# Reordered vector work in a four-layer graph network: z*h ahead of the tanh, gamma ahead of the deviation, and one more round in the first pass

**Trace summary.** The page is one execution under the profiler, slowest core; times in us unless marked ns, Lnnn a source line. Parts: engine busy times, 40 slices in busy tenths (PEclk is TensorE's granted clock), DMA queues, the critical chain, the costliest instruction groups (busy, mean ns, idle before and its releaser), DMA issues.

```text
span 4979.0 us, 54193 instructions
## 1 busy us (share of the span) xinstructions
PE 3919.7 (79%) x11433; PEld 1838.5 (37%) x11433; DVE 3140.6 (63%) x4618; ACT 2724.0 (55%) x4062; POOL 2490.7 (50%) x2768
## 2 busy tenths in 40 slices
PE   4989898897787777876878879978887778688531
PEld 2444444443333333323434334434333333244431
DVE  3766777676777777765767767756665556555431
ACT  2666666665656565663545556645555555555310
POOL 5243342426777666206746646444514343177376
PEclk9999999999898999988999999999998999899765
DMA  4221111112232322218946635433423333144331
GB/s 59 50 63 49 58 53 47 58 47 65 56 81 55 79 74 61 67 36 124 154 98 166 155 105 158 143 90 92 106 81 89 96 93 96 54 110 115 131 110 38
DMA packets 615154, 430.60 MB, mean 86 GB/s; under 512 B 428655, under 2 KB 431897, under 8 KB 614967
## 3 DMA queue, kind: packets, MB, share of 16 engines
q1 hardware_dynamic: 462473, 360.80, 24.4%
q0 software_dynamic: 76800, 64.99, 8.2%
q10 hardware_dynamic: 75714, 3.14, 1.6%
HBM read 252.30 MB, written 180.01 MB: 87 GB/s over the span
## 4 chain that ended last, share of the span: by engine, by line
PE 56%; issue 12%; ACT 11%; DVE 11%; POOL 8%; DMA 1%; SPq 1%; ACTq 0%; POOLq 0%; DVEq 0%
PE PA L497 22%; PE PB L488 14%; PE PB L497 6%; POOL rows L1667 5%; PE PA L529 4%; POOL out L1739 3%; ACT L727 2%; PE PB L482 2%; ACT R L736 1%; PE PA L474 1%; PE PA L467 1%; ACT R L738 1%; ACT Z L745 1%; ACT R L745 1%; DVE R L1070 1%
## 5 line engine op out<-in xcount | busy, mean ns | idle before, releaser
L1667 POOL DMA_INDIRECT rows<-table,gi x1000 | 981.6, 982 | 382.6 <-issue 280.5
L488 PE MATMUL PB<-R,mean_block 128*128 128x512 f32 x1726 | 908.2, 642 | 135.8 <-ACT R L736 122.1
L736 ACT ACTIVATE R<-PA,bcent 128x512 f32<-128x512 f32 x863 | 581.9, 686 | 676.7 <-PE PA L497 664.7
L738 ACT ACTIVATE R<-PB,eps 128x512 f32<-128x512 f32 x863 | 592.7, 687 | 343.5 <-PE PB L488 342.4
L1667 POOL DMA_INDIRECT rows<-in_x,gi x600 | 597.1, 995 | 212.7 <-issue 170.8
L1017 DVE SCALAR_TENSOR_TENSOR X<-PA,bcent,R 128x512 f32<-128x512 f32 x419 | 312.5, 750 | 566.1 <-ACT R L738 555.7
L497 PE MATMUL PA<-Y,wcentred 128*128 128x512 f32 x888 | 476.1, 637 | 117.7 <-DVE Y L1060 105.8
L488 PEld LDWEIGHTS PB<-R,mean_block 128*128 128x128 f32 x1726 | 294.8, 198 | 731.4 <-issue 557.6
L1017 DVE SCALAR_TENSOR_TENSOR Z<-PA,bcent,R 128x512 f32<-128x512 f32 x444 | 330.9, 745 | 285.0 <-ACT R L738 284.2
L1070 DVE SCALAR_TENSOR_TENSOR R<-PA,bias,R 128x512 f32<-128x512 f32 x296 | 219.5, 749 | 433.7 <-PE PA L529 263.4
L1619 POOL COPY gi<-src_slot 128x8 int32 (+1 forms) x125 | 28.4, 227 | 766.6 <-PE PA L474 312.9
(11 more groups left out here) (260 smaller groups left out, 7185.3 us busy)
## 6 DMA issues: line engine op xcount, KB each, us to landing
SAME<-same_d SPq DMA_DIRECT2D x175, 256.5 KB
table<-rows_o SPq DMA_DIRECT2D x150, 256.0 KB, 2.2
table<-rows_o SPq DMA_DIRECT2D x300, 128.0 KB, 2.7
X<-state SPq DMA_DIRECT2D x150, 256.0 KB
DEG<-inv_degree_d SPq DMA_DIRECT2D x100, 256.0 KB
rows<-in_x SPq DMA_DIRECT2D x98, 256.0 KB
out<-rows_o SPq DMA_DIRECT2D x98, 256.0 KB, 2.9
state<-X SPq DMA_DIRECT2D x75, 256.0 KB
```

Source lines behind the costliest of these rows:

```text
L488: mm(PB[b][:, :], mean_block[:, :], R[b][:, :], start=True, stop=True)\
L736: lambda b: fn(R[b][:, :], PA[b][:, :], ACT.Square, bias=bcent[:, c:c + 1]))
L738: lambda b: fn(R[b][:, :], PB[b][:, :], ACT.Abs_reciprocal_sqrt, bias=eps[:, :]))
L1667: g.indirect_dma_start(to[b][:, c * D:c * D + D], None, from_, column_of(gi[b], 8 * k + j))\
```

**Starting point.**

| | us |
|---|---|
| median of 3 runs (4983.01 to 4985.87) | 4984.36 |
| the profiled execution | 4980.74 |
| its span | 4979.0 |
| TensorE busy in the span | 3919.7 (79%) |
| VectorE busy | 3140.6 (63%) |
| ScalarE busy | 2724.0 (55%) |
| GpSimd busy | 2490.7 (50%) |

**Reference program.**

```python
x = _layernorm(x + L0(x))   # attention: softmax over a node's edges
x = _layernorm(x + L1(x))   # three SAGE layers, see below
x = _layernorm(x + L2(x))   # two rounds of messages, each with a GRU cell
x = _layernorm(x + L3(x))   # edge MLP, mean over a node's edges
# L1, layer i:
h = agg @ w_l[i] + b_l[i] + x @ w_r[i]
h = relu(layer_norm(h, gamma[i], beta[i]))
x = h + (x @ w_res + b_res if i == 0 else x)
# L2, GRU cell with state h and message a:
r, z = sigmoid(i_r + h_r), sigmoid(i_z + h_z)
n = tanh(i_n + r * h_n)
h = (1.0 - z) * n + z * h
```

**Patch.** Three edits and what they need.

1. **GRU** (edge and node streams): `z*h` is formed right behind the resets, ahead of the wait for the tanh; for gates 1 X is added to it there too. Behind the tanh stand `(z - 1) * n` and one subtraction. The instructions per tile are three for gates 0 and four for gates 1, as before.
2. **SAGE**: in the node stream `node_sage_layer` forms `(PA + bias) * gamma` as soon as the Square is done, ahead of the wait for `rstd`; then come `* rstd` and one instruction `max(Z, -beta) + kept`. What beta would have added is carried on in the biases of the later centrings (`shift`, `node_bcent`, made once in the setup by three one-column products and some small vector instructions). In the edge stream layer 0 folds b_res into beta and the maximum, which takes the place of L1054.
3. **First pass**: the node batches of src (`nodes_src`) yield between the turn and norm 0, as the edges of src do, so they have 10 rounds there; in the other passes they keep 9.

```diff
+    turned_ahead = lambda ph: ph in ("src", "nodes_src")
+    node_rounds_of = lambda ph: 10 if turned_ahead(NODES.get(ph, "")) else 9
...
-            n_edge, n_node = (ROUNDS[ph] - 1) * len(pairs) + 1, (ROUNDS["nodes"] - 1) * batches + bool(batches)
+            n_edge, n_node = (ROUNDS[ph] - 1) * len(pairs) + 1, (node_rounds_of(ph) - 1) * batches + bool(batches)
...
-                if not is_nodes(ph):
+                if turned_ahead(ph):
                     yield
                 product(ph, t, bs, PA, [(centre[:, :], X)], "centred0", ["x_in"])
...
             for i in range(2):
-                last = mm(PB[1][:, i * P:(i + 1) * P], brow_raw[:, i, :], ident[:, :], start=True, stop=True)
+                mm(PB[1][:, i * P:(i + 1) * P], brow_raw[:, i, :], ident[:, :], start=True, stop=True)
+            for i, n in enumerate(("wr1", "wr2", "wfc")):
+                last = mm(PB[1][:, 2 * P + i:2 * P + i + 1], wc[n], shift[:, i:i + 1], start=True, stop=True)
...
                     if i == 0:
-                        v.tensor_scalar(Z[b][:, :], Z[b][:, :], 0.0, bcol["bres"], ALU.max, ALU.add)\
-                            .then_inc(sem_of(ph, "relu"), per(ph))
-                        wait(dve, ph, "relu", t, b)
                         wait(dve, ph, "residual_mm", t, b)
-                        op = v.tensor_tensor(Y[b][:, :], PB[b][:, :], Z[b][:, :], ALU.add)
+                        op = v.scalar_tensor_tensor(Y[b][:, :], Z[b][:, :], bcol["bres"], PB[b][:, :], ALU.max, ALU.add)
...
+            def node_sage_layer(ph, t, bs, i):
+                l = 1 + i
+                for b in bs:
+                    wait(dve, ph, f"squared{l}", t, b)
+                    v.tensor_scalar(Z[b][:, :], PA[b][:, :], centre_bias(ph, l), bcol[f"g{i}"], ALU.add, ALU.mult)\
+                        .then_inc(sem_of(ph, "times_gamma"), per(ph))
+                for b in bs:
+                    wait(dve, ph, f"times_gamma{i}", t, b)
+                    wait(dve, ph, f"rstd{l}", t, b)
+                    v.tensor_tensor(Z[b][:, :], Z[b][:, :], R[b][:, :], ALU.mult).then_inc(sem_of(ph, "normed"), per(ph))
+                    wait(dve, ph, f"normed{l}", t, b)
+
+                    if i == 0:
+                        wait(dve, ph, "residual_mm", t, b)
+                    kept_part = PB if i == 0 else Y
+                    v.scalar_tensor_tensor(Y[b][:, :], Z[b][:, :], less_beta[:, i:i + 1], kept_part[b][:, :],
+                                           ALU.max, ALU.add).then_inc(sem_of(ph, "added"), per(ph))
...
                 for b in bs:
-                    wait(dve, ph, f"tanh{r}", t, b)
-                    v.tensor_tensor(tmp[b][:, :], st[b][:, :], R[b][:, :], ALU.subtract)\
-                        .then_inc(sem_of(ph, "diff"), per(ph))
-                for b in bs:
-                    wait(dve, ph, f"diff{r}", t, b)
-                    v.tensor_tensor(tmp[b][:, :], tmp[b][:, :], Z[b][:, :], ALU.mult)\
-                        .then_inc(sem_of(ph, "scaled"), per(ph))
-                for b in bs:
-                    wait(dve, ph, f"scaled{r}", t, b)
-                    v.tensor_tensor(Y[b][:, :], tmp[b][:, :], R[b][:, :], ALU.add)\
-                        .then_inc(sem_of(ph, "hidden"), per(ph))
+                    wait(dve, ph, f"sig_z{r}", t, b)
+                    v.tensor_tensor(tmp[b][:, :], st[b][:, :], Z[b][:, :], ALU.mult).then_inc(sem_of(ph, "held"), per(ph))
                 if r == 1:
                     for b in bs:
-                        wait(dve, ph, "hidden1", t, b)
-                        v.tensor_tensor(Y[b][:, :], Y[b][:, :], X[b][:, :], ALU.add)\
-                            .then_inc(sem_of(ph, "summed"), per(ph))
+                        wait(dve, ph, "held1", t, b)
+                        v.tensor_tensor(tmp[b][:, :], tmp[b][:, :], X[b][:, :], ALU.add)\
+                            .then_inc(sem_of(ph, "held_sum"), per(ph))
+
+                for b in bs:
+                    wait(dve, ph, f"tanh{r}", t, b)
+                    v.scalar_tensor_tensor(R[b][:, :], Z[b][:, :], 1.0, R[b][:, :], ALU.subtract, ALU.mult)\
+                        .then_inc(sem_of(ph, "let_in"), per(ph))
+                for b in bs:
+                    wait(dve, ph, "held0" if r == 0 else "held_sum", t, b)
+                    wait(dve, ph, f"let_in{r}", t, b)
+                    v.tensor_tensor(Y[b][:, :], tmp[b][:, :], R[b][:, :], ALU.subtract)\
+                        .then_inc(sem_of(ph, "hidden" if r == 0 else "summed"), per(ph))
```

More of the change, by code:

```diff
@@ L55, in build @@
     norm = lambda l: [f"{s}{l}" for s in ("centred", "squared", "variance", "rstd", "normed")]
-    sage = lambda i: norm(1 + i) + [f"scaled_norm{i}", f"added{i}"] + (["residual_mm", "relu"] if i == 0 else [])
+    sage = lambda i: norm(1 + i) + [f"scaled_norm{i}", f"added{i}"] + (["residual_mm"] if i == 0 else [])
+    node_sage = lambda i: norm(1 + i) + [f"times_gamma{i}", f"added{i}"] + (["residual_mm"] if i == 0 else [])
     gru = lambda r: [f"{s}{r}" for s in ("gate_r", "gate_z", "gate_n", "sig_r", "sig_z", "reset", "tanh",
-                                         "diff", "scaled", "hidden")]
+                                         "held", "let_in")] + (["hidden0"] if r == 0 else ["held_sum"])
     src_row = ["row_product", "row_squared", "row_variance", "row_rstd", "row_normed"]
     gru_in = lambda r: [f"{s}{r}" for s in ("gates_rz", "gate_n", "sig_low", "sig_r", "sig_z", "reset", "tanh",
-                                            "diff", "scaled", "hidden")]
+                                            "held", "let_in")] + (["hidden0"] if r == 0 else ["held_sum"])
     by_row = ["row_product", "row_centred", "row_squared", "row_variance", "row_rstd", "row_normed"]
@@ L65, in build @@
              + ["summed"] + norm(5))
+    node_chain = (["turned_in", "x_in"] + norm(0) + node_sage(0) + node_sage(1) + node_sage(2) + norm(4) + gru(0)
+                  + gru(1) + ["summed"] + norm(5))
     saves = sum((save(l) for l in range(1, 6)), [])
@@ L115, in build @@
             count[k] = base[ph, k] + turns[ph, k] * tiles
-    ROUNDS = {"src": 10, "d0": 9, "d1": 3, "d2": 3, "d3": 4, "d4": 4, "d5": 5, "d6a": 3, "d6b": 2, "nodes": 9}
+    ROUNDS = {"src": 10, "d0": 9, "d1": 3, "d2": 3, "d3": 4, "d4": 4, "d5": 5, "d6a": 3, "d6b": 2}
     SCANS = [("d0", 4)] + [(f"d{k}", 1) for k in (1, 2, 3)] + [("d4", 2), ("d5", 2), ("d6a", 1), ("d6b", 1)]
@@ L234, in build, with centre_bias @@
         NC = 8
+        shift = sb("shift", [P, 3])
+        less_beta = sb("less_beta", [P, 3])
+        node_bcent = sb("node_bcent", [P, 3])
         bcent = sb("bcent", [P, NC])
         b1col = sb("b1col", [P, 1])
+        beta_res = sb("beta_res", [P, 1])
         gate_b = sb("gate_b", [P, 4])
+        def centre_bias(ph, l):
+            return node_bcent[:, l - 2:l - 1] if is_nodes(ph) and l in (2, 3, 4) else bcent[:, norm_bias[l]:norm_bias[l] + 1]
         norm_bias = {0: 0, 1: 1, 2: 2, 3: 3, 4: 4, 5: 5, 6: 6, "6d": 7}
@@ L323, in take_turns @@
             for _, nodes, i in order:
-                stream, count, rounds = (node, n_node, ROUNDS["nodes"]) if nodes else (edge, n_edge, ROUNDS[ph])
+                stream, count, rounds = (node, n_node, node_rounds_of(ph)) if nodes else (edge, n_edge, ROUNDS[ph])
                 next(stream)
@@ L730, in _, with norm_of @@
             RSQRT, LOG_EXP, GATES = "abs_reciprocal_sqrt_and_small", "natural_log_exp_and_others", "sigmoid_and_others"
-            def norm_of(ph, t, bs, l, bias_id=None):
+            def norm_of(ph, t, bs, l):
                 need_tables(RSQRT)
-                c = norm_bias[l if bias_id is None else bias_id]
                 per_tile(ph, t, bs, f"squared{l}", [f"centred{l}"],
-                         lambda b: fn(R[b][:, :], PA[b][:, :], ACT.Square, bias=bcent[:, c:c + 1]))
+                         lambda b: fn(R[b][:, :], PA[b][:, :], ACT.Square, bias=centre_bias(ph, l)))
                 per_tile(ph, t, bs, f"rstd{l}", [f"variance{l}"],
```

26 lines of the change are left out of this document (18 added, 8 removed).

**After the run.** Run time stayed within half a per cent, down by 0.4%.

The changed kernel takes 4963.94 us (median of 5, 4957.62 to 4976.32) against 4984.36: ratio 0.996, interval 0.9948 to 0.9971, or 20.4 us less. The forecast was 4951, 33.5 less.

A forecast was written before the change was run, and what follows sets the result against it. TensorE was taken to bound src, TensorE or VectorE d0, GpSimd's gathers d2 (d1, d6a alike). Terms -7 -30 -22 +24 +1.5 = -33.5 from 4984.4 gave 4951 us; range 4868 to 4996, own case 4905 to 5000.

The forecast's parts named there:

- src, the mechanism: Src, mid step: counted from T, the end of the last gates' matmuls, the sage round starts at T+25.6, today 23.6 us.
- The new wait: TensorE in src: norm 5's centring waits on the GRU's last subtraction, 4 to 5 us twelve times.
- src, the size: Turn one round ahead in src: each of 12 batches loses 2 us, +24 us (bounds -59 to +48).
- the x_in wait: TensorE's wait in src for ScalarE's x_in copy: 58.4 us in 12 waits before, forecast near 40 us after.
- d0: Gamma ahead of the deviation in d0: 2.3 us saved per batch, 13 batches, -30 us (range -15 to -45).
- The price of a layer: Node tile, gamma edit: layer 1 or 2 costs VectorE the same as before; the instruction reading PSUM taken at 0.684 us.
- Tails: Ends of passes, last batch without edge work: 5 us each for d1 to d4, 2 for d0; -22 us (-8 to -34).
- the third rival: Saved waits are covered by ScalarE in d0 and by gathers in the tails; total near 4984 us; chance 0.12.
- d1 "unchanged": Sign that the forecast is right: d1, like d6b, keeps its length.
- GRU: z*h ahead of the tanh: 0.27 us off each of 26 edge pairs in d4 and d5, -7 us (0 to -14).
- The first: Rival: the turn covers x_in and norm 5's gap is filled, src loses 59 us; about 4872 us; chance 0.17.
- The second: Rival: the gap behind src's node gates costs more, eating all gains from 4.8 us per batch; 4999 to 5037; chance 0.13.

The follow-up runs named there:

- no_turn: The changed kernel without its third edit (node batches of src turn and centre in one round again): 4932.9 us, ratio 0.9889 to the kernel before.
- node_first: The changed kernel with each node round of src ahead of the edge round of the same index, turn still a round ahead: 4911.5 us, ratio 0.9854.
- after_pad: The changed kernel with 32 one-column clears on VectorE in the setup: 4960.8 us, ratio 0.9957.
- before_pad: The kernel before with 32 one-column clears on VectorE in the setup, nothing else: 5009.7 us, ratio 1.0045.
- turn_only: The kernel before with the third edit alone (node batches of src turn a round ahead of their centring): 5029.6 us, ratio 1.0089.
- gru_pad: The kernel before with the GRU edit and 32 one-column clears on VectorE in the setup: 4971.0 us, ratio 0.9974.

**Why the prediction was right or wrong, point by point.**

- **src, the mechanism.** Right almost line by line. With T = 517.84 + 1.72 = 519.6: norm 5's centring at T+6.3 (forecast 6.4), variance from T+9.8 (9.8), edge centring T+16.3, which ends at T+18.2 (17.9), the edge's variance T+20.3 (20.1); the sage round at T+25.9 (25.6); over the loop turn (T = 607.3) it starts behind the variance of 637.49, at T+32.0 (32.1). The new wait was forecast at 4 to 5 us twelve times and is 4.2, thirteen times. no_turn and node_first show that it is this gap that costs.
- **src, the size.** This is the term that was mis-sized: +24, and 31.0 is measured. I had the other two edits at nothing in src; without the turn they end it 2.4 us sooner, and the turn ahead takes that back. src itself is 29.4 longer, 2.24 us a batch where I had 2, by the centring of norm 5 (7.97 late in the first batch, 34.84 in the thirteenth), plus 2.5 that lie ahead of or behind these. So 24 + 2.9 + 2.5 + 2.4 = 31.8 us, which is what lies between src of no_turn and of the changed kernel. I also wrote that the x_in wait would stay near 40 us; my own walk had it at the loop turns alone, and 31.7 in 6 is what that gives.
- **d0.** -27.4 for -30, near, but partly by luck. Only 9.2 + 6.0 us of it are the two waits of the earlier trace rows; TensorE's busy time fell by 12 more (802.7 to 790.7 between the same marks), at a granted clock of 0.92 for 0.91. I had counted all of it as waits, and nearly all as gamma's. By the kernels with one edit, gamma's alone takes 2.0 us off the wait on the sage layers, where I had 1.9 a batch ahead of norm 4, and the GRU edit takes 10.7. What gamma's does take off is 9.9 us of TensorE's busy time and, most of the rest, its waits for ScalarE's Square (19.3 to 12.0) and for norm 4's X (12.5 to 8.3). The price of a layer missed as well. VectorE's groups by form in the changed kernel (count, busy us, mean ns, idle before):

```profile
L1093 DVE TENSOR_TENSOR Z<-Z,R 128x512 f32<-128x512 f32 x294 | 201.2, 684 | 14.4 <-ACT R L752 13.5
...
L1088 DVE TENSOR_SCALAR Z<-PA,node_bcent,bias 128x512 f32<-128x512 f32 x196 | 150.2, 801 | 44.3 <-ACT R L750 43.7
L1099 DVE SCALAR_TENSOR_TENSOR Y<-Z,less_beta,Y 128x512 f32<-128x512 f32 x196 | 147.4, 752 | 21.2 <-DVE Z L1093 0.9
```

  The instruction that reads PSUM takes 0.80 us where I took 0.684, and the one with -beta 0.75 where L1060 took 0.693. With 0.745 for today's first instruction (L1017), a tile's layer 1 or 2 costs VectorE 0.80 + 0.68 + 0.75 = 2.24 us, 2.01 before; I had them equal. By the Trainium skill, "VectorE: DVE Perf Modes", Why PSUM operands drop a tier, an fp32 instruction with a PSUM operand stays in the slowest mode. The trace agrees, 0.80 us against 0.57 from SBUF (L1049), but the row lies further up than the 0.684 of the forecast, which is an instruction with a constant where this one has two operands per partition.
- **Tails.** From norm 5 of a pass's last batch but one to that of its last: d1 74.3 us before, 68.9 after; d2 71.9 and 66.9; d4 92.0 and 86.5; d0 75.2 and 73.8. Forecast 5, 5, 5 and 2. d3's did not come: 75.9 and 75.3. Of GpSimd's 7.4 us in d2 1.3 are left. By these marks some 17.8 of the -22 are there, but they do not all reach the time: d1 to d4 together, where I had -20 from the tails and -3.5 from the GRU, are 8.8 us shorter in no_turn, 11.8 in after_pad and 1.5 longer in the changed kernel's profile. Where the rest went is not shown; tails that end on gathers, as in the third rival, would be one way.
- **d1 "unchanged".** Wrong: +11.1 in this profile and +4.8 in after_pad's. In this one it is TensorE's wait for gathered rows, 47.1 us in 7 before and now (TensorE's waits in d1 of the changed kernel)

```profile
PE PA L489 <- DMA rows<-table,gi: 58.1, 8, 22.5
```

  Seven of the eight kernels with gamma's edit have a longer d1, by 4.4 to 11.1 us, but so has before_pad, without any of the edits (+4.5); what it is stays open.
- **GRU.** The 0.27 us per pair is right in d4 (0.28). The -7 for d4 and d5, though, stood as if the rest of the time could not answer: alone the edit came out at +10, from the stands in d5 and a longer last stretch; with d5 alike it is worth 13 to 15, and 25 to 27 where gamma's edit is in, for a reason that is not shown. In d5 the wait on the gates did not fall at all (26.6 us in 7 before, 28.6 in 8 after); TensorE's busy time did (445.8 to 441.7).
- **The rivals.** The first fell: src is longer. It came half true in node_first, where 18.5 us of x_in stay saved. The second fell for the changed kernel (2.2 us a batch, 4.8 was its point), and in turn_only too, though that kernel is slower than before. The third fell in d0, which did not hide the gain; for the tails it stays open.

The sum: 31 in place of 24, and the other edits together 51.7 in place of 57.5, make 20 in place of 33.5. The 51.7 is nearer than its terms: in no_turn d1 to d4 gave 8.8 us of 23.5, d5 10.7 of 3.5, and the last stretch, which I had at nothing, took 6.0.

**What to carry to other kernels.**

When two streams are woven, a round that is added to one of them moves all its later rounds against the other: ask which long piece of the other stream covered each chain of short dependent steps, and whether it still stands there. Read the gap first, then move the order by one; here that was worth 52 us where the edit itself had lost 31. And before an edit of a few us is judged by its time alone, shift the code by some instructions that do nothing: if the time moves as much as the edit, compare kernels with the same shift and the same stands, pass by pass.

**What the runs showed of the hardware that I had not expected.**

- Thirty-two clears in the setup moved a kernel of 4984 us by +25.6, and its neighbour by -23.4. Of that d5 with its two stands holds 17.1 and 14.0 us; in before_pad 8.7 of the 17.1 are TensorE's longer busy time (444.9 to 453.6). The rest lies in the other passes, up to 7 us in each, and is not explained.
- Seven of the eight kernels with gamma's edit have such stands at the loop turns of d0 too, 32.3 us in 5 in the changed kernel ahead of `SAME` (L1194), where the kernel before has none. The stands seem to cost little there: before_pad and gru_pad have them as well (17.1 and 16.3 us), and their d0 is 3.2 and 6.0 us shorter than in the kernel before.
- The last stretch has two lengths, 649 to 653 us in nine of these fourteen kernels and 658 to 660 in the other five, with the same work. A step of d6a in the kernel before and in no_turn (columns as the earlier trace rows):

```profile
4445.12:4537.55 92.43, 81.56 (x297) 38.70 (x296) 48.14 (x66) 53.95 (x85) 69.62 (x72) 1.00 0.43 114
```

```profile
4392.74:4488.34 95.60, 84.79 (x297) 40.60 (x296) 48.03 (x64) 54.24 (x85) 71.39 (x75) 0.96 0.39 111
```

  The same 297 matmuls at a granted clock of 1.00 and of 0.96: 3.2 us a step. What decides between the two was not tried.
